# Contiguous weight chunks and half token blocks in DRAM, and the order of two DVE subtractions at the start, in an eight-core attention and FFN kernel

## The diff under test

In DRAM the input `w_t` gets the order matrix, chunk, input, output, so that a chunk is one piece of 256 KB; before, a chunk was 128 rows of 2 KB, 8 KB apart. `x_t` gets the order block, half, partition, chunk of the half, token, so that half a block is one piece of 512 KB; before, it was 128 rows of 4 KB, 8 KB apart. The layout in SBUF is as before. The output weight, loaded in one transfer, is now read as four rows of 2 KB for each partition. The core's own tokens `xq_t` lie as before. On DVE the low part of the first chunk of token block 0 comes ahead of the low part of the first weight chunk.

```diff
-                sp.dma_start(w_raw(n), w_t[n // KC, :, n % KC, :]).then_inc(w_loaded[n], 16)
+                sp.dma_start(w_raw(n), w_t[n // KC, n % KC]).then_inc(w_loaded[n], 16)
...
                 sp.dma_start(raw_tokens(i)[:, ks, :],
-                             x_t[b][:, ks, :] if kind == "b" else xq_t[:, ks, :]).then_inc(x_loaded[2 * i + half], 16)
+                             x_t[b, half] if kind == "b" else xq_t[:, ks, :]).then_inc(x_loaded[2 * i + half], 16)
...
-            sp.dma_start(x_raw[:], w_t[G - 1]).then_inc(wo_loaded, 16)
+            sp.dma_start(x_raw[:], w_t[G - 1].rearrange("k p c -> p k c")).then_inc(wo_loaded, 16)
...
             for n in range(NW + 1):
                 if n < NW:
                     scale_and_mask(n)
-                if 2 <= n <= KC:
+                if 1 <= n <= KC:
                     low_tokens(0, n - 1)
                 if n:
                     low_weights(n - 1)
-                if n == 1:
-                    low_tokens(0, 0)
...
-        "x_t": x.reshape(NB, BLK, KC, P).transpose(0, 3, 2, 1),
-        "w_t": np.stack([w[n].T.reshape(KC, P, C).transpose(1, 0, 2) for n in "vkqo"]),
+        "x_t": x.reshape(NB, BLK, 2, 2, P).transpose(0, 2, 4, 3, 1),
+        "w_t": np.stack([w[n].T.reshape(KC, P, C) for n in "vkqo"]),
```

## The computation

```python
wg = w.reshape(O, g, GROUP_SIZE)
scale = jnp.clip(jnp.mean(jnp.abs(wg), axis=-1, keepdims=True), EPS)
wn = wg / scale
q = jnp.where(wn > THRESHOLD, 1.0, jnp.where(wn < -THRESHOLD, -1.0, 0.0))
w = (q * scale).reshape(O, I)
...
q = split_heads(x @ w_q.T)
k = split_heads(x @ w_k.T)
v = split_heads(x @ w_v.T)
q, k = _apply_rope(q, cos, sin), _apply_rope(k, cos, sin)
scores = jnp.einsum('bhqd,bhkd->bhqk', q, k) * scale
probs = jax.nn.softmax(jnp.where(causal, -jnp.inf, scores), axis=-1)
y = jnp.einsum('bhqk,bhkd->bhqd', probs, v)
x = _layernorm(x + y @ w_o.T)
x = _layernorm(x + _ffn(x, w_gate, w_up, w_down, s_gate, s_up, s_down))
```

## The kernel as it stood

| | before |
|---|---|
| median of 3 runs | 279.98 us (279.7 to 280.33) |
| the profiled execution's own time | 281.9 us |
| its span on the slowest core | 280.0 us (cores 276.7 to 280.0) |
| TensorE matmul busy | 264.8 us (95%) |
| DVE, ScalarE, GpSimd busy | 198.3, 134.2, 122.0 us |
| granted TensorE clock, mean of a core | 0.991 to 0.997 |
| DMA | 52.81 MB in 17578 packets, mean 189 GB/s |

### Profiler output for the unedited kernel

One profiled execution on the slowest core, in us unless ns is written; L12 is line 12 of the kernel. 1 busy time (PEld: TensorE's weight loads), 2 busy tenths in 40 slices (PEclk: granted clock), 3 DMA queues, 4 the chain that ended last, 5 costly groups with the idle time before them and its releaser, 6 DMA issues.

```text
span 280.0 us, 5492 instructions; the slowest of 8 cores (276.7 to 280.0 us)
## 1 busy us (share of the span) xinstructions
PE 264.8 (95%) x2077; PEld 211.6 (76%) x2077; DVE 198.3 (71%) x311; ACT 134.2 (48%) x237; POOL 122.0 (44%) x114
## 2 busy tenths in 40 slices
PE   8598899999999999999999999999999989999990
PEld 7365677897867777777787777878778779999980
DVE  1494578886995889888539999889799475631145
ACT  1566875126753402233235758666675537333320
POOL 2324948499980446799700233040221014532311
PEclk9999999999999999999999999999999999999998
DMA  5993379958369982448999999999940000000001
GB/s 51 316 282 103 113 232 277 376 229 310 157 176 301 295 200 80 185 153 218 341 257 332 316 306 322 342 342 339 333 173 2 1 0 4 0 2 0 0 2 75
DMA packets 17578, 52.81 MB, mean 189 GB/s; under 512 B 1968, under 2 KB 2480, under 8 KB 15280
## 3 DMA queue, kind: packets, MB, share of 16 engines
q1 hardware_dynamic: 17552, 52.46, 60.3%
HBM read 33.58 MB, written 18.87 MB: 187 GB/s over the span
## 4 chain that ended last, share of the span: by engine, by line
PE 76%; DMA 10%; issue 4%; POOL 4%; DVE 3%; ACT 1%; POOLq 0%; SPq 0%
PE ps L429 30%; PE ps L1175 11%; PE ps L1031 10%; PE ps L472 6%; DMA wk_hi<-parts 6%; PE ps L1077 5%; PE ps L1187 5%; DMA x_raw<-x_t 4%; PE ps L1131 2%; POOL xt_lo L339 2%; POOL v_all L330 2%; PE ps L409 2%; PE ps L488 1%; PE ps L477 1%; PE ps L1108 1%
## 5 line engine op out<-in xcount | busy, mean ns | idle before, releaser
L714 DVE TENSOR_TENSOR pj_run_max<-ps,pj_run_max 128x896 f32<-128x896 f32 (+11 forms) x44 | 38.9, 884 | 11.5 <-PE ps L477 9.5
L1282 ACT ACTIVATE at_probs<-ps 128x1024 f32<-128x1024 f32 (+7 forms) x64 | 37.1, 621 | 20.3 <-PE ps L1037 19.1
L1345 DVE TENSOR_TENSOR at_acc<-at_probs,at_acc 128x896 f32<-128x896 f32 (+13 forms) x52 | 43.7, 841 | 3.7
L429 PE MATMUL ps<-wv_hi,xt_hi 128*128 128x512 f32 x64 | 29.4, 460 | 1.5 <-DVE wv_lo L668 1.1
L429 PE MATMUL ps<-xt_hi,wk_hi 128*128 128x512 f32 x64 | 27.5, 430 | 0.7 <-issue 0.7
L358 POOL TENSOR_TENSOR pj_rotated<-pj_rotated,pj_turned 128x512 f32<-128x512 f32 (+1 forms) x20 | 24.8, 1239 | 7.5 <-DVE pj_turned L703 7.1
L578 ACT ACTIVATE pj_k_hi<-pj_rotated 128x512 fp32r<-128x512 f32 x16 | 10.1, 630 | 34.5 <-POOL pj_rotated L358 34.5
L964 POOL TENSOR_TENSOR at_w_abs<-at_w_abs,at_w_sign 128x512 f32<-128x512 f32 x4 | 5.6, 1397 | 47.9 <-DVE at_w_abs L1352 47.9
L429 PE MATMUL ps<-wv_lo,xt_hi 128*128 128x512 f32 x64 | 25.2, 393 | 0.0
L429 PE MATMUL ps<-xt_hi,wk_lo 128*128 128x512 f32 x64 | 25.1, 392 | 0.0
L429 PE MATMUL ps<-wv_hi,xt_lo 128*128 128x512 f32 x64 | 25.0, 391 | 0.0
(11 more groups left out here) (174 smaller groups left out, 602.7 us busy)
## 6 DMA issues: line engine op xcount, KB each, us to landing
parts<-pj_k_hi SPq DMA_DIRECT2D x32, 256.0 KB, 5.2
xt_hi<-parts SPq DMA_DIRECT2D x5, 1024.0 KB, 14.0
xt_lo<-parts SPq DMA_DIRECT2D x5, 1024.0 KB, 15.5
parts<-pj_run_max SPq DMA_DIRECT2D x1, 4096.0 KB, 19.3
parts<-pj_k_lo SPq DMA_DIRECT2D x16, 256.0 KB, 5.9
v_all<-w_t SPq DMA_DIRECT2D x12, 256.0 KB, 8.2
x_raw<-x_t SPq DMA_DIRECT2D x6, 512.0 KB, 8.8
wk_lo<-parts SPq DMA_DIRECT2D x3, 1024.0 KB, 15.5
```

Source lines behind the costliest of these rows:

```text
L429: last = nc.tensor.matmul(to, lhs, rhs, start=(k == 0 and n == 0), stop=(k == KC - 1 and n == 2))
L714: nc.vector.tensor_tensor(there, here, there, ALU.max).then_inc(max_taken, 1)
L1282: nc.scalar.activation(to, here[:, :, :, seen(e)], ACT.Exp, scale=SCALE).then_inc(exp_done, 1)
L1345: nc.vector.tensor_tensor(a, p, a, ALU.add).then_inc(added, 1)
```

## On the chip

The kernel needs nearly the same time, 0.39% less.

| | before | after |
|---|---|---|
| median | 280.23 us (12 runs of this comparison) | 279.29 us (12 runs) |
| ratio to before, 95% interval | | 0.9961 [0.9948, 0.9974] |
| the profiled execution's own time | 281.9 us | 279.2 us |
| spans of the cores in it | 276.7 to 280.0 us | 275.0 to 276.9 us |
| median landing of a 256 KB weight chunk, from issue | 8.2 us | 5.3 us |

The kernel is faster by 0.4%, 1.1 us by the ratio (0.0039 x 280.2). The ratio leaves out one slow execution of the kernel before, at 312.05 us. The two profiled executions differ by 3.1 us on their slowest cores, but the one of before was itself 1.7 us above its median, so a good part of that difference belongs to this one execution and is not what the change is worth.

What follows compares the result with a forecast made beforehand. The prediction took TensorE's steady stretch from about 35 us as the bound, reached through a chain of waits ending at GpSimd. Sum: 280.0 - 0 (swap) - 0.4 (layout) = 279.6 us; it predicted 279.5 us, range 278.0 to 280.8 us.

Steps and rivals of the forecast that it cites:

- The bound on TensorE: TensorE, busy 95% of the span, seldom rests from about 35 us on; only what shifts that steady stretch counts.
- The swap is worth nothing: On DVE at block 0: TensorE does averaging matmuls before its products anyway, so the swap alone gives about 0 us.
- The layout is worth 0.4 us: DMA loads up to chunk 5: closer addresses raising the rate 3 to 5% would give 0.6 to 0.9 us; about half taken.
- The way to the other side: Shifted loads change ScalarE's fixed order; GpSimd's chain to 34.85 us grows by 1.3 us, giving 281.2 us; slower had chance 0.20.
- The output weight in four pieces: Output weight's load becomes four pieces of 2 KB a partition, but is needed long after; no time was put down.

## Afterwards

### Why the time fell by 0.4%, and what the prediction got right and wrong

**The main cause.** In the old layout the first loads read rows at a distance of 8 KB in DRAM and were slow: 65 GB/s from 4 to 6 us on the slowest core, at a DMA share of 1.13, and the first weight chunk in use at 7.3 to 8.4 us. With contiguous pieces the chunk was in use at 3.3 to 3.7 us. From 2 to 8 us the cores moved 101 to 169 GB/s before and 210 to 280 GB/s after. The layout alone, with the order on DVE as before, gave 0.9964 of the time, as much as the whole change (0.9961), and the exchange of the two subtractions alone gave 1.0003. The distance of 8 KB is needed for it: with the same separate pieces 10 KB apart the first chunk was in use at 3.5 to 4.0 us and the time was 0.9943 of before. It is not enough for it: from 10 to 12 us the kernel before read at the same distance and moved 398 to 418 GB/s, more than with contiguous pieces (281 to 354). That the slow start comes from addresses falling on the same part of the memory, with eight cores starting together, would fit both, but it is an inference; no run here looks inside the DRAM. In the Trainium skill, "DMA: Bandwidth & Descriptors", section "Latency and other measured facts", copies with row distances at large powers of two run below full rate, and a padding of a few KiB, or contiguous tiles, is given as the cure. The runs agree with both cures, with a padding of 2 KB. They differ from its rates: its copies still ran at 207 GB/s at the smallest distance listed, 512 KiB, and here 8 KB was slow at the start.

**The bound on TensorE.** The prediction took it that only a shift of TensorE's steady stretch counts. Right. Over eight cores before and after, a core's span is the start of its first averaging matmul plus 268.6 to 269.3 us, plus up to 3 us where weight chunk 5 comes late.

**The swap is worth nothing.** Right: with only the two subtractions exchanged the kernel took 1.0003 [0.9986, 1.002] of before. It brings the first product forward by 0.25 us (6.31 to 6.06 us after the averaging), no more, since an averaging matmul stands ahead of the product as the prediction said, and the end does not move.

**The layout is worth 0.4 us.** Here is the step that missed: the prediction assumed a rate higher by 3 to 5% until chunk 5 lands, and halved what that gives, because "no row shows that the strides cost anything". The measured gain was 1.1 us, and the rate from 2 to 8 us rose from 111 to 260 GB/s, slowest core against slowest core. The low rate of 65 GB/s in 4 to 6 us stood in the prediction, but as a given; the share of 1.13 beside it, against 1.02 at 398 GB/s later, was not weighed. DMA engines that are busy and move little are held up by something about these transfers, and their addresses were what the change altered. That the predicted 279.5 us lies so near the measured 279.29 us is partly luck. The gain was put too small by about 0.7 us, but the sum began at 280.0 us where the kernel before took 280.23 us in the comparison, the ratio's 1.1 us is 0.9 us between the two medians, and the last step from 279.6 to 279.5 us has no reason given.

**What the sum left out.** The prediction followed the loads only to chunk 5 and put nothing down for the first chunk, which starts the averaging. That chunk came 4 us earlier, and the gain was 1.1 us. The rest was taken back ahead of the first averaging matmul, where the kernel keeps TensorE busy with 16 matmuls on constants until 6.4 to 7.8 us. Before, they were done before the chunk came, and on every core the chain of waits began with a load; now it begins with them on every core, and the averaging moved by 0.2 to 2.5 us only, from between 8.0 and 9.1 us to between 6.4 and 7.8 us, and least on core 5, which became the slowest (7.99 to 7.82 us). With 24 of them in place of 16 the kernel took 1.0014 of before, and spans stayed 268.6 to 269.1 us after the averaging. With 8 the averaging starts at 4.8 to 4.9 us, chunk 5 is waited for on every core, and the time is 0.9943 [0.9923, 0.9963] of before, not clearly better than with 16. The second part of the gain is chunk 5: waited for on six of eight cores before, its use beginning as late as 21.07 us; after, on four of eight, at 16.3 to 18.0 us. Only one of these four lost more than half a microsecond by it, and it ended at 276.7 us, just ahead of the two latest starters (276.8 and 276.9 us).

**The way to the other side** was that loads at other times lengthen GpSimd's chain. It did not come about. On the slowest core that chain ended earlier, not later: its last low part of tokens ran at 30.17 us, before at 33.56 us.

**The output weight in four pieces** of 2 KB a partition was put down as free. No run isolates it. The 384 packets more in the profile (17962 against 17578) fit this load, 128 pieces cut into four each. With rows 10 KB apart it was read in one piece, and that kernel was no slower (0.9943).

### What to carry to other kernels

Where the DMA engines are busy and move a fraction of the rate that they reach later, look at the distance of the rows in DRAM before taking the low rate as given, and try a padded or a contiguous layout, on every input in the queue: with the weights alone contiguous, the cores moved 154 to 198 GB/s from 2 to 8 us, with the tokens too 210 to 282, though the two times, 0.9979 and 0.9964 of before, are not clear of each other. When a load comes 4 us earlier, find what stands next in line for its first user. Filler on TensorE that was sized to end with the old load becomes the wait itself.

### What the runs showed of the hardware

With rows of 2 and 4 KB at a distance of 8 KB and eight cores loading at once, the cores moved 101 to 169 GB/s from 2 to 8 us; at a distance of 10 KB they moved 227 to 254. It is a matter of the start: from 10 to 12 us the 8 KB went with 398 to 418 GB/s, the 10 KB with 262 to 339. Nor was the start always slow: with only the subtractions exchanged, in the old layout, one core had its first chunk in use at 3.95 us.

The matmuls on constants ran at two paces in the same program. TensorE's rows of the table of stretches on cores 5 and 6 of the changed kernel, first core 5, then core 6 (stretch, busy, count, granted clock, DMA share, GB/s):

```profile
3.00:4.00 1.00, 1.00 (x7) 1.00 1.06 326
...
5.00:6.00 1.00, 1.00 (x6) 1.00 0.64 219
```
```profile
3.00:4.00 1.00, 1.00 (x7) 1.00 1.13 234
...
5.00:6.00 1.00, 1.00 (x12) 1.00 0.53 129
```

Both cores ran only matmuls on constants up to then. Core 6 had doubled its pace by 5 us, core 5 only after 7 us, and that is why its averaging started 1.4 us later. The granted clock is listed as 1.00, the upper level of 2.4 GHz, in all these rows, so the pace is read from the counts. The Trainium skill, "TensorE: Matmul & The Clock Gate", section "Part 1: The HAM clock gate", states that the array starts at 1.2 GHz and that the moment of the rise to 2.4 GHz varies from run to run; the counts of 6 or 7 and 12, and their change at different times on two cores of one execution, agree with that; the clock column does not show it.
